# More products of ones in the first attention layer of a fused kernel, most of them ahead of its first scores

## What was changed

The count of the first group of products of ones goes from 16 to 55. On TensorE 34 of them (7 before) stand ahead of the first rank step and 21 (9 before) behind it, and the lists of all engines are laid anew, for the most part in the first attention and at the seams with the network and the second attention. The beginning of TensorE's list:

```diff
-BUSY_TIMES = (16, 30, 24)
+BUSY_TIMES = (55, 30, 24)
...
     "tensor": one_by_one(
-        "busy0 5, project0 2, busy0 1, project0 1, busy0 1, project0 3, rank0 2, busy0 2, rank0 1, busy0 1, rank0 2, "
-        "busy0 1, rank0 1, busy0 1, rank0 2, busy0 1, rank0 1, busy0 1, rank0 1, busy0 1, rank0 2, peaks0 1, rank0 2, "
-        "project0 1, rank0 2, busy0 1, prob0 2, project0 1, rank0 1, prob0 1, rank0 1, prob0 1, peaks0 1, prob0 1, "
...
+        "busy0 9, project0 2, busy0 5, project0 1, busy0 9, project0 1, busy0 4, project0 1, busy0 2, project0 1, "
+        "busy0 5, rank0 2, busy0 3, rank0 1, busy0 1, rank0 1, busy0 1, rank0 2, busy0 1, rank0 1, busy0 1, rank0 1, "
+        "busy0 1, rank0 1, busy0 1, rank0 1, busy0 1, rank0 1, peaks0 1, busy0 2, rank0 2, project0 1, rank0 2, prob0 "
+        "1, busy0 1, prob0 1, rank0 1, project0 1, rank0 1, prob0 1, busy0 1, prob0 1, rank0 1, prob0 1, peaks0 1, "
...
```

## The program it belongs to

```python
def _L0_attn_ref(x, w_qkv, w_proj):          # x: 32 x 256 x 128, 16 heads of 8
    ...
    q = q * cos + _rotate_half(q) * sin
    k = k * cos + _rotate_half(k) * sin
    attn = jax.nn.softmax(jnp.einsum('bhqd,bhkd->bhqk', q, k) * hd ** (-0.5), axis=-1)
    out = jnp.einsum('bhqk,bhkd->bhqd', attn, v)
    out = out.transpose(0, 2, 1, 3).reshape(B, N, D)
    return out @ w_proj
```

## Where the time went without the edit

| | before |
|---|---|
| time, median of 3 (us) | 426.91 |
| profiled execution: time, and span of its slowest core (us) | 427.6, 425.7 |
| spans of the 8 cores (us) | 420.4 to 425.7 |
| TensorE busy (share, matmul instructions) | 398.3 us (94%, 3726) |
| VectorE busy | 322.7 us (76%) |
| ScalarE busy | 287.4 us (68%) |
| products of ones at the start: steps, MATMUL records | 16, 32 |

### Profiler output for the unedited kernel

How to read it: one execution, slowest core, us unless ns; L and a number is a source line. 1 busy time by engine, 2 the same in 40 slices (tenths; PEclk the granted TensorE clock), 3 DMA queues, 4 the chain that set the end, 5 groups by cost and what they waited for, 6 DMA issues and landing times.

```text
span 425.7 us, 10302 instructions; the slowest of 8 cores (420.4 to 425.7 us)
## 1 busy us (share of the span) xinstructions
PE 398.3 (94%) x3726; PEld 276.9 (65%) x3726; DVE 322.7 (76%) x732; ACT 287.4 (68%) x573; POOL 185.0 (43%) x289
## 2 busy tenths in 40 slices
PE   7699987999998899999999989999999999999898
PEld 6444443456876676665545567776877777778687
DVE  4676998885318584888998979889889796976565
ACT  1315785776335368567578688798988888989642
POOL 6364681210101002214177759691949394662022
PEclk9757996999999999999999999999999999999999
DMA  6654320023000303022003043101010101010000
GB/s 145 138 126 131 87 64 16 3 50 133 2 0 2 77 0 80 7 77 67 17 3 78 3 107 108 40 2 39 2 40 2 38 4 38 2 39 15 3 12 26
DMA packets 26945, 19.42 MB, mean 46 GB/s; under 512 B 4208, under 2 KB 23664, under 8 KB 26896
## 3 DMA queue, kind: packets, MB, share of 16 engines
q1 hardware_dynamic: 24304, 17.59, 16.0%
q10 hardware_dynamic: 2592, 1.18, 1.1%
HBM read 8.60 MB, written 0.52 MB: 21 GB/s over the span
## 4 chain that ended last, share of the span: by engine, by line
PE 63%; DVE 15%; POOL 7%; issue 6%; ACT 5%; DMA 2%; SPq 1%; DVEq 0%; POOLq 0%; ACTq 0%
PE psum L85 17%; DVE attention_row_max L631 5%; PE psum L593 5%; PE psum L546 5%; PE psum L1919 4%; PE psum L1798 4%; PE psum L576 3%; POOL local_qk L1539 3%; PE psum L1297 3%; POOL local_rlength L1551 3%; PE psum L1318 3%; PE psum L1272 2%; PE psum L1219 2%; DVE local_terms L1363 2%; ACT local_prob_q L1491 2%
## 5 line engine op out<-in xcount | busy, mean ns | idle before, releaser
L631 DVE TENSOR_REDUCE attention_row_max<-psum 128x2 f32<-128x512 f32 x128 | 82.2, 684 | 20.1 <-PE psum L546 19.4
L675 ACT ACTIVATE attention_prob<-psum 128x512 f32<-128x512 f32 x128 | 72.5, 597 | 30.0 <-PE psum L576 26.6
L1539 POOL TENSOR_TENSOR local_qk<-local_terms 128x256 f32<-128x256 f32 x64 | 45.3, 728 | 28.9 <-DVE local_terms L1363 28.7
L1551 POOL TENSOR_TENSOR local_rlength<-local_length_held,base_minus_half 128x8 f32<-128x8 f32 x32 | 53.4, 1669 | 2.7
L1491 ACT ACTIVATE local_prob_q<-psum,local_bias,local_rlength 128x128 f32<-128x128 f32 x128 | 48.4, 463 | 4.7 <-DVE local_bias L1398 4.2
L85 PE MATMUL psum<-network_hid,network_h_parts 128*128 128x512 f32 x192 | 48.0, 400 | 1.6 <-DVE network_whole L976 1.6
L546 PE MATMUL psum<-attention_k_stack,attention_q_stack 64*128 64x256 bf16 x256 | 43.1, 293 | 6.0 <-DVE attention_row_max L631 2.8
L85 PE MATMUL psum<-local_w_qkv_parts,local_shifted_parts 128*128 128x512 f32 x144 | 45.8, 427 | 1.1 <-DVE local_shifted_parts L90 0.4
L576 PE MATMUL psum<-attention_q_stack,attention_k_stack 64*128 64x256 bf16 x256 | 40.5, 281 | 2.6 <-ACT attention_prob L675 2.1
L85 PEld LDWEIGHTS psum<-network_hid,network_h_parts 128*128 128x128 f32 x192 | 35.0, 188 | 10.8 <-DVE network_whole L976 2.0
L1363 DVE TENSOR_TENSOR local_terms<-psum,local_rotary 128x512 f32<-128x512 f32 x64 | 41.0, 682 | 1.3 <-ACT local_squares L1450 1.3
(11 more groups left out here) (223 smaller groups left out, 930.5 us busy)
## 6 DMA issues: line engine op xcount, KB each, us to landing
attention_q_stack<-attention_qk_part SPq DMA_DIRECT2D x48, 64.0 KB, 2.0
attention_k_stack<-attention_qk_part SPq DMA_DIRECT2D x30, 64.0 KB, 2.0
local_v_middle<-local_v SPq DMA_DIRECT2D x12, 132.0 KB, 2.3
local_w_qkv<-in_local_w_qkv SPq DMA_DIRECT2D x2, 768.0 KB, 6.7
attention_k_stack<-attention_qk_part ACTq DMA_DIRECT2D x18, 64.0 KB, 2.1
network_whole<-in_ffn_h SPq DMA_DIRECT2D x1, 1024.0 KB, 8.0
network_hid<-in_ffn_h SPq DMA_DIRECT2D x1, 1024.0 KB, 6.3
gated_w<-in_gated_w SPq DMA_DIRECT2D x2, 384.0 KB, 3.8
```

The source lines that it names most:

```text
L631: self.nc.vector.tensor_reduce(self.row_max[m % 2][:, :, 2 * u + e], self.scores_q[e], AX.X, ALU.max).then_inc(self.max_found, 1)
L675: self.nc.scalar.activation(self.prob[u % 4][:, e, :, :], self.scores_k[e], ACT.Exp, scale=float(HD) ** -0.5).then_inc(self.exp_done, 1)
L1539: nc.gpsimd.tensor_tensor(to[:, :, e, :], own[:, :, e, :], other[:, :, 1 - e, :], ALU.add).then_inc(self.added, 1)
L1551: nc.gpsimd.tensor_tensor(self.rlength[m % T_RING][:, use, :], self.length2_held[:, use, :], self.consts["minus_half"][:, 0:LHEADS], ALU.p ...
```

## Timing with the edit

New time over old: 0.992, so faster.

| | before | after |
|---|---|---|
| time, median (us) | 427.54 | 423.55 |
| ratio of the times, 95% interval | 1 | 0.992 (0.9895 to 0.9945) |
| profiled execution: time, slowest span (us) | 427.6, 425.7 | 423.55, 421.7 |
| median span of the 8 cores (us) | 424.0 | 419.1 |
| TensorE busy, matmul instructions | 398.3 us, 3726 | 398.2 us, 3804 |

Medians are of 19 runs each. The kernel became 0.8% faster, 4 us. TensorE is busy as long as before with 78 more matmul records: what the new products cost, the others gave back. A few executions of both kernels took over 445 us, with one die at a lower clock; the ratio leaves them out.

What follows compares the result with a forecast made beforehand. Up to 80 us TensorE and VectorE limit in turns, then TensorE. Core 4's 420.4 us plus 6 late minus 3 absorbed gives 423.4; with wall time 1 to 2 us above the span, 425.0 us, range 418.5 to 432.

Steps and rivals of the forecast that it cites:

- The price of a product: Added filler products on TensorE: 0.4 to 0.5 us each, 16 to 19 us for all 39.
- First scores 5 to 7 us late: Start of the kernel: 27 more products ahead make the first scores leave at 24 to 26 us instead of 18.9.
- The clock comes back: With the gap before the second element's projection filled, every core runs at full clock from 5 to 60 us.
- VectorE sets the pace once it is fed: In the scores, VectorE's row maxima set the pace, so a faster TensorE does not win back the late start.
- Worth of the slow stretch: Half-clock stretch on the old kernel's slow cores: shortening it is worth about 5 us (420.4 against 425.7).
- The second drop of the clock, at 60 to 70 us: Clock drop near 65 to 75 us: goes away only in the strongest case to the other side, 418 us.
- its case of 418 us: Whole kernel: the late start vanishes in old waits and the second clock drop also goes, giving 418 us.
- The sum: Whole kernel: 420.4 + 6 late - 3 absorbed = 423.4 us, wall time 1 to 2 us above, so 425.
- The late start: First scores: 6 us late in the sum, of which VectorE's idle time absorbs 3 us.

## Review

### Why the prediction's time held although several of its steps failed

The main cause of the gain is the clock at which TensorE runs the first scores: with 7 products ahead of them in place of 34, and all else as in the change, the kernel took 429.3 us, no better than the old one. The new order of the lists is needed too: the products in the old order gave 426.25 us, the new order without them 428.86. Of the old kernel, 140 of 192 core executions had a mean granted clock under 0.986. The 35 lowest of them, under 0.970, took 425.8 us in the median, and the 52 at 0.986 and above 420.2. With the change 135 of 136 were at 0.986 or above, with a median of 419.3. The time is that of the slowest of eight cores, so moving every core to the good side took the slowest span from 425.7 to 421.7 us, and the time from 427.54 to 423.55.

- **The price of a product (failed).** The prediction took 0.4 to 0.5 us from five products that ran in 2.50 us "at full clock", 16 to 19 us for all 39, of it 11 to 13 for the 27 ahead of the first scores. Those five ran at half speed; the clock of the profile's windows reads 1.00 there, but the projection pair beside them took 1.06 us where the same pair takes 0.59 later. At full speed nine take 2.17 us, 0.24 each, and one between scores takes 0.42 from its start to the next score. The 0.39 us of the shortest row, the lower price, is the length of one product's row, not what one in a line of them adds. With 27 more ahead and 12 more among the scores that is 27 x 0.24 + 12 x 0.42, about 11.5 us, 6.5 of it ahead, and much of both falls in idle time. The Trainium skill, "TensorE: Matmul & The Clock Gate", Part 1, has it that "the default state is throttled, and activity releases the throttle"; the trace agrees (4.05 us for nine products at the start, 2.17 at 8 us). By that rule the first rows of a trace are a poor price list.
- **First scores 5 to 7 us late (failed).** They came 0.8 us earlier (medians over the cores 17.9 us with the change, 18.7 before). The added products stood in idle time, before the weights arrived and while other engines worked, and since the clock rose earlier the first projection was shorter by about 1.7 us (four pairs at 0.43 in place of 0.85 from start to start).
- **The clock comes back (right), but the reason given failed.** The forecast of a full clock from 5 to 60 us held on seven of eight cores; core 7 dipped at 45 to 50 us. The prediction blamed the idle time of 3 us ahead of the second projection, and read the half clock behind it and that at 20 to 25 us as one stretch. With nine products in that gap and no more behind it, five of eight cores still ran the scores at half clock and the kernel took 429.66 us. With the gap left open and all the others kept, it took 422.86. Pauses that did harm lie later: in the old kernel the slowest core was fast again at 16.5 us (0.71 us for the product of v), waited 1.61 us for the DMA of the stacks and was slow from 19.2 us on (1.10 us for two products). With 7 products ahead and the new order one core did the same, with a wait of 1.80 us. Not every core goes that way: two of the old kernel's cores were still slow at the scores and never fast between (0.50 over 15 to 20 us), and with the nine products in the gap one core kept the clock through a wait of 1.29 us while another lost it around one of 1.01.
- **VectorE sets the pace once it is fed (borne out).** On a core at full clock VectorE was busy 18.0 of the 20 us from 20 to 40 us, with 21 products among the scores as with 9, and 13.2 on the slowest core of the old kernel.
- **Worth of the slow stretch (about right).** The prediction had 5 us, by comparing two cores of the old trace. With 7 products ahead of the scores in place of 34, in one execution, two cores had the clock back in time and took 420.5 us in the median, the six others 427.4: 7 us.
- **The second drop of the clock, at 60 to 70 us (put in the tail).** The prediction let it vanish only in its case of 418 us. It did vanish, by the new lists and not by the products. The old lists with the new products dipped to 0.62 to 0.83 on all cores at 60 to 70 us and took 426.25 us; the new lists with the old products had no dip on seven of eight cores there, but half clock before, and took 428.86. Together they took 423.55. So the products win the time and the lists keep it; the lists alone cost 0.35%, which fits a first product with v at 38.7 us in the median of the cores, against 37.1 before. In the 2.7 us between 426.25 and 423.55 the dip weighs more than the order: with the old lists the cores with the longest dip took 423.7 us and the five without one 420.6, against 419.1 with the new lists. That is an estimate from few cores.
- **The sum.** The prediction took the 420.4 us of the old kernel's fastest core, added 6 for the late start, took off 3 that VectorE's idle time would absorb, and came to 425 with 1 to 2 us of wall time above the span. The last term was right (1.85 us). The late start did not occur, so there was nothing to absorb either, and the 3 us that the two terms leave stand against 1.3 measured (420.4 to 421.7), which came from something the sum did not have: on core 7 the DMAs of a later stack held TensorE for 2.6 us at 43 us, and that core ended at 421.7, while the median of the eight was 419.1. That the total came within 1.5 us is luck; it is no proof of the steps.

Not separated: whether the 12 added products among the scores do anything (9 in place of 21 gave 422.32 us, with an overlapping interval), and which of the products ahead are needed (26 of them, with the gap left open, gave the whole gain).

### What to carry to other kernels

In this kernel filler products were worth their place where they led without a pause into a dense stretch that a slow clock would prolong (ratio 0.988 with the widest gap left open); filling the widest idle gap earlier, and nothing behind it, gave nothing (ratio 1.006). Check what a new order does to the stretches behind: the old order lost more than half of what the clock had won. Before pricing anything off a trace, check the speed of the rows by an operation that also occurs later. With a per-core metric, compare the cores of one execution: those that fell on either side of a clock change give a first price for it before any experiment (5 us from the old trace, 7 us in a kernel where the cores split cleanly).

### What the runs showed of the hardware

- The clock column reads 1.00 over the first microseconds of every kernel here, while durations show half speed until about 5 to 9 us. The page "TensorE: Matmul & The Clock Gate" of the Trainium skill, under "Seeing it yourself", warns that clock events on trn2 "have been **observed to be unreliable**" and advises a cross-check; here a pair of 256-column matmuls (1.06 or 0.59 us) is the check.
- A full TensorE does not by itself mean a risen clock. With the nine products in the gap alone, core 1 was busy 5.00 of 5 us in each window from 20 to 35 us and stayed at 0.50. That work was scores (bf16 matmuls of 64 rows) and single products in turn. In the kernel with only the gap left open, core 0 fell to half speed over the gap (1.06 us for a pair at 13.0 us) and was back at 16.2 us (0.60), after f32 projections and four products in a row. What of the work makes the difference is not shown.
- The same program gives cores on both sides of the change in one execution (420.3 and 428.5 us). What decides which is not shown: of two cores with pauses of 1.65 us each and then 1.29 and 1.01 us ahead of the first scores, the one with the longer pause kept the clock.
